# The low part of a recurrent state from a five-element prefix scan in place of a tensor_tensor_reduce

## The chip, the cores and the metric

One core of one Trainium2 chip. The metric is the device time of one execution in microseconds, as the median of several runs; the profile is of one further execution. The engines are named as in the profile: PE (TensorE matmul), PEld (TensorE weight load), DVE (VectorE), ACT (ScalarE), POOL (GpSimd), SP (SyncE).

## The reference, cut to what matters

A recurrence over 512 time steps runs for 2 sequences of 128 features, and its states go through a feed-forward layer with 8 experts, of which the router picks one for each token.

```
xp = einsum('bld,de->ble', x, Wx)                       # B, T, D = 2, 512, 128
def step(h, xt):
    h_new = tanh(xt + h @ Wh)
    return h_new, h_new
hs = scan(step, h0, xp over time)                       # h0 = cond_1024
onehot = one_hot(argmax(hs @ Wr + br), 8)
h = gelu(einsum('bsd,edh->bseh', hs, W1) + b1)          # 8 experts, 384 hidden
y = einsum('bseh,ehd->bsed', h, W2) + b2
out = x + einsum('bsed,bse->bsd', y, onehot)
```

## The kernel before, in words

Features lie on the 128 partitions. The 512 steps are cut into 16 chunks of C = 32 steps; a chunk has N = 64 tokens (2 sequences by 32 steps). Step t of chunk c has the slot s = t mod 32. While chunk c runs its recurrence, the feed-forward layer of chunk c - 1 is threaded through the same 32 slots: in each slot every engine first does its part of the recurrent step and then its share of the layer, in an order written out by hand. The last chunk's layer runs after the recurrence. Engines wait on each other by counting semaphores.

A state is held as two fp16 numbers: `hi`, and `lo`, which is (exact state - hi) times UP = 1024. One step goes so:

- TensorE (`step`, lines 509 to 528) makes an estimate of the next pre-activation in `early` from the projected input `xp16` (L518) and from `head`, the rounded exact state (L523). It then adds to the column of `pre` for this step `Wh_pair` times `hi` of the step before, twice (L511), waits for `lo_ready`, and adds `Wh_low` times `lo` (L511 again), which releases `summed`.
- ScalarE takes the tanh of that column of `pre` twice: into `state` (fp32, in PSUM, L275) and into `head` (fp16, L277). Later in the slot it takes the tanh of `early` into `hi` for the next step (L281).
- VectorE (`split_state`, L367) waits for `state` and makes `lo` from `state` and `hi` with `low_part`, a tensor_tensor_reduce. On the chip this is two instructions: the main one and a read of its accumulator into `extreme`. `extreme` is used nowhere. The semaphore `lo_ready`, for which TensorE waits, is raised by the second.

`hi` and `lo` are laid out [feature, chunk parity, sequence, step], `pre` and `xp16` in the same order, so the two columns of a step lie 32 elements apart (`columns`, lines 212 to 217), and the 64 tokens of a chunk lie side by side for the layer.

The layer of a chunk, by slots: the router's logits by three TensorE matmuls with 64 columns of `hi` or `lo` as weights (slot 0, L582 and L583); the choice of an expert on VectorE (slots 0 and 1); the choice spread over the partitions by matmuls with the identity (slots 2 and 3, L591), scaled by ScalarE (L310); masked inputs `hm_hi`, `hm_lo` on VectorE (slots 4 to 6, L414, L420); then 6 expert matmuls in each slot from 7 to 31 (L560, L570), with GELUs on ScalarE (L314, L316) and the split and masking of their results on VectorE (L367, L436, L441). For the last chunk the masks are made a second time in other banks (L599).

The next chunk's input is projected in four slots of each chunk (`project_x`, L506; S_XP, in chunk 0 S_XP0) and taken over by ScalarE into `xp16` (`take_projection`, L291; slots S_XC, S_XC0). In chunk 0 the slots also carry the splitting of the weights into fp16 pairs (L324, L328, L372).

Behind its work of a slot TensorE runs a fill, matmuls whose results nobody reads (`keep_busy`, L534); `fill_behind` (line 63) gives the number of columns for each slot.

SyncE loads the inputs in the order of its queue, x of chunk 0 first, and stores a chunk's result when `y_ready` comes. ScalarE's queue loads `Wh` and the first state.

Of the kernel before, what the change touches and what calls it, by code (L numbers as in the profile page):

```python
# [7 lines left out]
F16 = mybir.dt.float16  # L8
ACT = mybir.ActivationFunctionType

B, T, D = 2, 512, 128
E, H = 8, 384
KB = H // 128
C = 32
# [8 lines left out]
FFN_SCALE = UP * WUP  # L23

# [31 lines left out]
S_XP0, S_XC0 = (19, 22, 25, 28), 30  # L56
# [6 lines left out]
def fill_behind(c, s):  # L63

    if c == 0:
        return 320 if s in S_XP0 else 576 if s < C // 2 else 640
    if s < S_MM:
        return (512, 640, 384, 384, 576, 640, 640)[s]
    return 0 if s in S_XP else 256
# [12 lines left out]
def build(nc, head_x, head_h, xT, W1, W2, small, bias, out):  # L82
    ctx = ExitStack()
    with ctx:
# [38 lines left out]
        hi = sb("hi", [D, 2, B, C], F16)  # L123
        lo = sb("lo", [D, 2, B, C], F16)
        extreme = sb("extreme", [128, 1 + KB])
# [21 lines left out]
        state = ps("state", [128, 256, B])  # L147
# [36 lines left out]
        e_ready = sem("e_ready")  # L184
        s_ready = sem("s_ready")
# [6 lines left out]
        onehotT_ready = sem("onehotT_ready")  # L192
        mask_made = sem("mask_made")
# [13 lines left out]
        state_flat = state[:, 0:HALF * N // B, :].rearrange("p k b -> p (k b)")  # L207
# [4 lines left out]
        def columns(buf, q, s):  # L212
            if buf is pre:
                return pre[:, q, s:s + C + 1:C]
            if buf is xp16:
                return xp16[:, q, s:s + C + 1:C]
            return buf[:, q, :, s]
# [54 lines left out]
        def _(act):  # L272
            def step(t, q, s):
                act.wait_ge(summed, t + 1)
                nc.scalar.activation(state[:, 0, :], columns(pre, q, s), ACT.Tanh, scale=1 / PRE).then_inc(s_ready, 1)  # L275
# [27 lines left out]
            def ffn_slot(c, s):  # L303
                if c == LAST and s == S_MASK + 1:
                    last_masks()
# [33 lines left out]
            act.wait_ge(table_zeroed, 1)  # L339
            nc.scalar.activation(table[:, 1:2], table[:, 0:1], ACT.Gelu)  # L340
# [24 lines left out]
        def _(dve):  # L365
# [8 lines left out]
            def split_state(t, q, s):  # L374

                if t:
                    dve.wait_ge(s_ready, t + 1)
                else:
                    dve.wait_ge(h_ready, 1)
                low_part(columns(lo, q, s), state[:, 0, :], columns(hi, q, s), 0).then_inc(lo_ready, 1)  # L380

            def ffn_slot(c, q, s):
                chunk_hi = hi[:, q:q + 1, :, :].rearrange("p o b s -> p o (b s)")
                chunk_lo = lo[:, q:q + 1, :, :].rearrange("p o b s -> p o (b s)")
# [10 lines left out]
                elif s == 1:  # L395
# [6 lines left out]
                                            first[:, 0:1], None, ALU.is_equal).then_inc(onehot_ready, 1)  # L402
                if c == LAST and s == S_HM:
# [22 lines left out]
                for k in range(KB):  # L426

                    if s == S_GELU[k] + (c == LAST):
                        dve.wait_ge(g_ready, KB * c + k + 1)
                        low_part(g_lo[:, k, :], g[:, k, :], g_hi[:, k, :], 1 + k).then_inc(g_lo_ready, 1)  # L430
                    elif s == S_GELU[k] + (c < LAST):
                        if c == LAST:
                            if k == 0:
                                dve.wait_ge(mask_up_ready, 2 * c + 2)
# [30 lines left out]
            nc.vector.memset(table[:, :], 0.0).then_inc(table_zeroed, 1)  # L465
            dve.wait_ge(head_x_loaded, 16)
# [34 lines left out]
        def _(pe):  # L501
# [71 lines left out]
            def ffn_slot(c, q, s):  # L573
# [4 lines left out]
                if s == 0:  # L578
                    chunk_hi = hi[:, q, :, :].rearrange("p b s -> p (b s)")
                    chunk_lo = lo[:, q, :, :].rearrange("p b s -> p (b s)")  # L580
                    for i in range(2):
                        nc.tensor.matmul(z[0:N, 1, 64:64 + E], chunk_hi, Wr_pair[:, i, :], start=(i == 0), stop=False)  # L582
                    nc.tensor.matmul(z[0:N, 1, 64:64 + E], chunk_lo, Wr_low[:, :], start=False, stop=True)\  # L583
                      .then_inc(logits_made, 1)
                for half in range(2):
                    if s == S_MASK + half:
                        if half == 0:
                            pe.wait_ge(onehot_ready, c + 1)
                        for e in range(HALF):
                            own = onehot[:, 0, half * HALF + e:half * HALF + e + 1]  # L590
                            last = nc.tensor.matmul(mask_of(c, half)[:, e, :], own.to_broadcast([128, 128]),  # L591
                                                    ident16[:, 0:N], start=True, stop=True)
# [100 lines left out]
```

## Time and profile before

| what | us |
|---|---|
| runs: median (lowest to highest of 3) | 343.55 (342.95 to 345.67) |
| the profiled execution | 344.12 |
| its span, first to last instruction | 342.0 |
| busy in the span: PE, PEld, DVE, ACT, POOL | 333.4, 268.8, 170.3, 214.3, 1.1 |

Times in a profile are microseconds from the start of the span unless marked ns. Matmuls are pipelined and their ends are modelled, so a busy PE is not PE at its peak. An instruction's time runs until its result is written; the next one of the same engine may start before that. The granted clock is a share of TensorE's full 2.4 GHz; it has two levels here, 1.00 and 0.50 (1.2 GHz).

### The profile page before, as it was taken

The numbers are of one execution on the slowest core, as the hardware profiler recorded it, in microseconds if no ns is written. First come the engines' busy times: TensorE is split into PE (matmuls) and PEld (weight loads), VectorE is DVE, ScalarE is ACT, GpSimd is POOL, SyncE is SP. The second block draws the span as 40 slices with busy tenths as digits, with TensorE's granted clock in tenths as the row PEclk, the third lists the DMA queues.
The fourth block names the chain that finished last, engine by engine and source line by source line (L and its number), as shares of the span: only waits on it lengthen the run. The fifth ranks groups of instructions, "written<-read, shape, count | busy, mean of one in ns | idle before, by whom it ended". The sixth has DMA issues, their size and how long they took to land.

```text
span 342.0 us, 15223 instructions
## 1 busy us (share of the span) xinstructions
PE 333.4 (97%) x5931; PEld 268.8 (79%) x5931; DVE 170.3 (50%) x1439; ACT 214.3 (63%) x1713; POOL 1.1 (0%) x15
## 2 busy tenths in 40 slices
PE   5999999999999999999999999999999999999997
PEld 4788878788787887888778888887888787887886
DVE  2774544454454535545354454535545454454545
ACT  5985666566666666666566566656656566566652
POOL 1000000000000000000000000000000000000000
PEclk9967999999999999989999898999989999899989
DMA  7600000000000000000000000000000000000000
GB/s 246 234 2 2 4 6 3 4 7 3 6 5 7 2 2 8 4 6 4 2 6 5 7 2 7 3 4 7 2 7 3 4 7 3 6 3 9 2 2 10
DMA packets 4390, 5.55 MB, mean 16 GB/s; under 512 B 2656, under 2 KB 2912, under 8 KB 4320
## 3 DMA queue, kind: packets, MB, share of 16 engines
q1 hardware_dynamic: 4176, 4.53, 4.1%
q8 instruction: 46, 0.75, 0.9%
q14 instruction: 24, 0.20, 0.2%
q10 hardware_dynamic: 144, 0.07, 0.1%
HBM read 4.07 MB, written 0.52 MB: 13 GB/s over the span
## 4 chain that ended last, share of the span: by engine, by line
PE 97%; issue 1%; DMA 1%; ACT 0%; DVE 0%
PE mask L534 20%; PE early L523 20%; PE pre L511 18%; PE z L560 11%; PE y L570 11%; PE early L518 6%; PE pre L506 4%; PE pre L534 4%; PE mask L591 1%; PE z L591 1%; PE z L582 1%; DMA head_x_sb<-in_head_x_dram 1%; PE z L542 1%; PE z L603 0%; PE pre L613 0%
## 5 line engine op out<-in xcount | busy, mean ns | idle before, releaser
L281 ACT ACTIVATE hi<-early 128x2 f16<-128x2 f32 x511 | 91.2, 179 | 117.9 <-PE early L523 114.9
L367 DVE CUSTOM_DVE_ANT_0 lo<-state,hi 128x2 f16<-128x2 f32 x512 | 85.5, 167 | 156.6 <-ACT state L275 130.1
L534 PE MATMUL mask<-Wh_pair,Wh_low 128*128 128x256 f16 (+2 forms) x577 | 131.9, 281 | 0.0
L511 PE MATMUL pre<-hi,Wh_pair 128*128 128x2 f16 x1022 | 97.9, 165 | 0.0
L518 PE MATMUL early<-xp,ident_up 128*128 128x2 f16 x511 | 91.5, 179 | 0.5 <-ACT xp L291 0.5
L523 PE MATMUL early<-head,Wh_pair 128*128 128x2 f16 x510 | 88.8, 174 | 1.9
L511 PE MATMUL pre<-lo,Wh_low 128*128 128x2 f16 x511 | 90.0, 176 | 0.0
L277 ACT ACTIVATE head<-pre 128x2 f16<-128x2 f32 x511 | 87.2, 171 | 0.0
L275 ACT ACTIVATE state<-pre 128x2 f32<-128x2 f32 x512 | 81.0, 158 | 0.7 <-PE pre L615 0.7
L523 PEld LDWEIGHTS early<-head,Wh_pair 128*128 128x128 f16 x510 | 51.2, 100 | 30.8
L518 PEld LDWEIGHTS early<-xp,ident_up 128*128 128x128 bf16 x511 | 51.4, 101 | 26.2 <-issue 2.7
L511 PEld LDWEIGHTS pre<-hi,Wh_pair 128*128 128x128 f16 x1022 | 63.9, 97 | 0.0
L534 PEld LDWEIGHTS mask<-Wh_pair,Wh_low 128*128 128x128 f16 x577 | 51.5, 101 | 2.8
L570 PE MATMUL y<-gm_hi,W_pair 128*128 128x64 f16 x768 | 52.2, 193 | 0.0
L511 PEld LDWEIGHTS pre<-lo,Wh_low 128*128 128x128 f16 x511 | 49.2, 96 | 0.0
L367 DVE DVE_READ_ACCUMULATOR2_ANT extreme<- 128x1 f32 x560 | 46.4, 83 | 0.0
L560 PE MATMUL z<-hm_hi,W_pair 128*128 128x64 f16 x768 | 44.7, 192 | 0.0
L570 PEld LDWEIGHTS y<-gm_hi,W_pair 128*128 128x128 f16 x768 | 35.0, 98 | 0.0
L560 PEld LDWEIGHTS z<-hm_hi,W_pair 128*128 128x128 f16 x768 | 31.6, 97 | 0.3 <-DVE hm_hi L407 0.2
L560 PE MATMUL z<-hm_lo,W_pair 128*128 128x64 f16 x384 | 28.8, 193 | 0.2 <-DVE hm_lo L420 0.2
L570 PE MATMUL y<-gm_lo,W_pair 128*128 128x64 f16 x384 | 26.3, 192 | 0.0
L436 DVE TENSOR_TENSOR gm_hi<-mask_up,g_hi 128x512 f16<-128x512 f16 x48 | 20.1, 419 | 0.9 <-ACT g_hi L314 0.9
(84 smaller groups left out, 289.3 us busy)
## 6 DMA issues: line engine op xcount, KB each, us to landing
W_sb<-in_W_dram SPq DMA_DIRECT2D x3, 512.0 KB, 6.3
W_sb<-in_W_dram SPq DMA_DIRECT2D x6, 256.0 KB, 7.4
out_dram<-y_sb SPq DMA_DIRECT2D x16, 32.0 KB, 1.5
x_sb<-in_xT_dram SPq DMA_DIRECT2D x1, 480.0 KB, 7.8
b_sb<-in_bias_dram SPq DMA_DIRECT2D x1, 256.0 KB, 7.9
head_x_sb<-in_head_x_dram SPq DMA_DIRECT2D x1, 96.0 KB, 2.4
head_h_sb<-in_head_h_dram ACTq DMA_DIRECT2D x1, 65.0 KB, 2.5
small_sb<-in_small_dram SPq DMA_DIRECT2D x1, 8.0 KB, 7.7
```

The source lines that it names most:

```text
L275: nc.scalar.activation(state[:, 0, :], columns(pre, q, s), ACT.Tanh, scale=1 / PRE).then_inc(s_ready, 1)
L277: nc.scalar.activation(rounded, columns(pre, q, s), ACT.Tanh, scale=1 / PRE).then_inc(h_ready, 1)
L281: nc.scalar.activation(columns(hi, q, s), early[:, 0, :], ACT.Tanh, scale=1 / PRE).then_inc(e_ready, 1)
L367: return nc.vector.tensor_tensor_reduce(out=out, in0=v, in1=v_hi, scale=UP, scalar=0.0, op0=ALU.subtract, op1=ALU.max, accum_out=extreme[: ...
L436: nc.vector.tensor_tensor(gm_hi[:, k, :, :], mask_up[:, :, :], g_hi[:, k:k + 1, :].to_broadcast([128, E, N]), ALU.mult)\
L506: nc.tensor.matmul(pre[rows, q, own], Wx_up[:, rows], x_of(c)[:, own], start=(i % 2 == 0), stop=True, skip_group_check=True).then_inc(xp_m ...
L511: return nc.tensor.matmul(columns(pre, q, s), weights, state_part, start=False, stop=True, skip_group_check=True)
L518: nc.tensor.matmul(early[:, 0, :], ident_up[:, :], columns(xp16, q, s), start=True, stop=False)
L523: nc.tensor.matmul(early[:, 0, :], Wh_pair[:, 0, :], rounded, start=False, stop=True)\
L534: nc.tensor.matmul(bank[:, 2 * N:2 * N + n], Wh_low[:, :], stream[:, 0:n], start=True, stop=True)
L560: nc.tensor.matmul(z[:, k % 2, 0:N], W1_pair[:, part % 2, own], (hm_hi, hm_lo)[part // 2][:, e, :], start=(e == 0 and part == 0), stop=False)
L570: nc.tensor.matmul(y[:, 0:N], W2_pair[:, part % 2, own], (gm_hi, gm_lo)[part // 2][:, k, e, :], start=(k == 0 and e == 0 and part == 0), s ...
```

## The change

`lo` comes from one tensor_tensor_scan over five elements: with r the running value, r = hi[i] * r - state[i], from r = 1. The five elements of a step in `hi` are (hi of sequence 0, -UP, 0, hi of sequence 1, -UP), those of `state` (state of sequence 0, 0, -1, state of sequence 1, 0). So r becomes hi - state, then (state - hi) * UP, then 1 again, and the same for the second sequence: `lo` of the two sequences stands in elements 1 and 4. The constants are written once, by memsets at the start. There is no accumulator read in this instruction. (`low_part` stays for the layer's `g_lo`.)

`hi` and `lo` are now [feature, parity, step, 5]. `pre`, `xp16` and the input and output are ordered by step and then sequence, so a step's two columns of `pre` and `xp16` are adjacent, while those of `hi`, `lo` and `state` lie three elements apart. For the masked inputs ScalarE copies the 64 tokens of `hi` and of `lo` side by side (`hi_flat`, `lo_flat`, slots 0 and 1 of the next chunk), and VectorE waits for both copies in slot 4. The router's logits are made for each sequence by itself, three matmuls with 32 columns of weights. The identity is read in the new order of tokens. In the last chunk the second masks are made directly behind the first. The projections of chunk 0 move to other slots, and the fill gets other sizes.

```diff
 FFN_SCALE = UP * WUP
+SCAN = 5
+HI_AT, LO_AT = slice(0, 4, 3), slice(1, 5, 3)
 LAST = NCH - 1
...
 S_XP, S_XC = (9, 15, 21, 27), 29
-S_XP0, S_XC0 = (19, 22, 25, 28), 30
+S_XP0, S_XC0 = (19, 23, 27, 30), 31
 S_IDENT = 2
...
     if c == 0:
-        return 320 if s in S_XP0 else 576 if s < C // 2 else 640
+        return 448 if s in S_XP0 else 576 if s < C // 2 else 704
     if s < S_MM:
-        return (512, 640, 384, 384, 576, 640, 640)[s]
-    return 0 if s in S_XP else 256
+        return (384, 704, 384, 448, 640, 704, 704)[s]
+    if s == C - 1:
+        return 384
+    return 0 if s in S_XP and c < LAST else 256
 FILL_ROUTING, FILL_MASKING = 2048, 512
...
         head = sb("head", [D, B], F16)
-        hi = sb("hi", [D, 2, B, C], F16)
-        lo = sb("lo", [D, 2, B, C], F16)
-        extreme = sb("extreme", [128, 1 + KB])
+        hi = sb("hi", [D, 2, C, SCAN], F16)
+        lo = sb("lo", [D, 2, C, SCAN], F16)
+        hi_flat = sb("hi_flat", [D, 2, N], F16)
+        lo_flat = sb("lo_flat", [D, 2, N], F16)
+        extreme = sb("extreme", [128, KB])
...
-        state = ps("state", [128, 256, B])
+        state = ps("state", [128, 512])
         early = ps("early", [128, 256, B])
...
         e_ready = sem("e_ready")
+        scan_zeroed = sem("scan_zeroed")
+        state_ready = sem("state_ready")
+        scan_ready = sem("scan_ready")
         s_ready = sem("s_ready")
...
         onehotT_ready = sem("onehotT_ready")
+        flat_ready = sem("flat_ready")
         mask_made = sem("mask_made")
...
         stored = [sem(f"stored_{q}") for q in range(2)]
-        state_flat = state[:, 0:HALF * N // B, :].rearrange("p k b -> p (k b)")
+        state_flat = state[:, 0:HALF * N]
         early_flat = early[:, 0:HALF * N // B, :].rearrange("p k b -> p (k b)")
...
         def columns(buf, q, s):
-            if buf is pre:
-                return pre[:, q, s:s + C + 1:C]
-            if buf is xp16:
-                return xp16[:, q, s:s + C + 1:C]
-            return buf[:, q, :, s]
+            if buf is pre or buf is xp16:
+                return buf[:, q, s * B:(s + 1) * B]
+            return buf[:, q, s, LO_AT if buf is lo else HI_AT]
         def before(q, s):
...
                 act.wait_ge(summed, t + 1)
-                nc.scalar.activation(state[:, 0, :], columns(pre, q, s), ACT.Tanh, scale=1 / PRE).then_inc(s_ready, 1)
+                nc.scalar.activation(state[:, HI_AT], columns(pre, q, s), ACT.Tanh, scale=1 / PRE).then_inc(s_ready, 1)
                 rounded = head[:, :] if t else columns(hi, q, s)
...
             def ffn_slot(c, s):
+                for part, (own, flat, at) in enumerate(((hi, hi_flat, HI_AT), (lo, lo_flat, LO_AT))):
+                    if s == part:
+                        act.wait_ge(lo_ready, (c + 1) * C)
+                        nc.scalar.copy(flat[:, c % 2, :].rearrange("p (s b) -> p s b", b=B), own[:, c % 2, :, at])\
+                          .then_inc(flat_ready, 1)
                 if c == LAST and s == S_MASK + 1:
...
             act.wait_ge(table_zeroed, 1)
+            act.wait_ge(state_ready, 1)
             nc.scalar.activation(table[:, 1:2], table[:, 0:1], ACT.Gelu)
...
                 else:
+                    dve.wait_ge(state_ready, 1)
+                    dve.wait_ge(scan_ready, 2)
                     dve.wait_ge(h_ready, 1)
-                low_part(columns(lo, q, s), state[:, 0, :], columns(hi, q, s), 0).then_inc(lo_ready, 1)
+                nc.vector.tensor_tensor_scan(lo[:, q, s, :], hi[:, q, s, :], state[:, 0:SCAN], 1.0,
+                                             ALU.mult, ALU.subtract).then_inc(lo_ready, 1)
             def ffn_slot(c, q, s):
-                chunk_hi = hi[:, q:q + 1, :, :].rearrange("p o b s -> p o (b s)")
-                chunk_lo = lo[:, q:q + 1, :, :].rearrange("p o b s -> p o (b s)")
+                chunk_hi, chunk_lo = hi_flat[:, q:q + 1, :], lo_flat[:, q:q + 1, :]
                 if c == 0 and s == 0:
...
                                             first[:, 0:1], None, ALU.is_equal).then_inc(onehot_ready, 1)
+                if s == S_HM:
+                    dve.wait_ge(flat_ready, 2 * c + 2)
                 if c == LAST and s == S_HM:
...
                         dve.wait_ge(g_ready, KB * c + k + 1)
-                        low_part(g_lo[:, k, :], g[:, k, :], g_hi[:, k, :], 1 + k).then_inc(g_lo_ready, 1)
+                        low_part(g_lo[:, k, :], g[:, k, :], g_hi[:, k, :], k).then_inc(g_lo_ready, 1)
                     elif s == S_GELU[k] + (c < LAST):
                         if c == LAST:
-                            if k == 0:
-                                dve.wait_ge(mask_up_ready, 2 * c + 2)
                             dve.wait_ge(g_hi_ready, KB * c + k + 1)
...
             nc.vector.memset(table[:, :], 0.0).then_inc(table_zeroed, 1)
+            nc.vector.memset(state[:, 0:SCAN], 0.0).then_inc(scan_zeroed, 1)
+            dve.wait_ge(scan_zeroed, 1)
+            nc.vector.memset(state[:, 2:3], -1.0).then_inc(state_ready, 1)
+            nc.vector.memset(hi[:, :, :, LO_AT], -UP).then_inc(scan_ready, 1)
+            nc.vector.memset(hi[:, :, :, 2], 0.0).then_inc(scan_ready, 1)
             dve.wait_ge(head_x_loaded, 16)
...
                 if s == 0:
-                    chunk_hi = hi[:, q, :, :].rearrange("p b s -> p (b s)")
-                    chunk_lo = lo[:, q, :, :].rearrange("p b s -> p (b s)")
-                    for i in range(2):
-                        nc.tensor.matmul(z[0:N, 1, 64:64 + E], chunk_hi, Wr_pair[:, i, :], start=(i == 0), stop=False)
-                    nc.tensor.matmul(z[0:N, 1, 64:64 + E], chunk_lo, Wr_low[:, :], start=False, stop=True)\
-                      .then_inc(logits_made, 1)
+                    for b in range(B):
+                        rows = z[b * C:(b + 1) * C, 1, 64:64 + E]
+                        for i in range(2):
+                            nc.tensor.matmul(rows, hi[:, q, :, HI_AT.start + b * HI_AT.step], Wr_pair[:, i, :],
+                                             start=(i == 0), stop=False)
+                        last = nc.tensor.matmul(rows, lo[:, q, :, LO_AT.start + b * LO_AT.step], Wr_low[:, :],
+                                                start=False, stop=True)
+                    last.then_inc(logits_made, 1)
                 for half in range(2):
...
                             last = nc.tensor.matmul(mask_of(c, half)[:, e, :], own.to_broadcast([128, 128]),
-                                                    ident16[:, 0:N], start=True, stop=True)
+                                                    ident16[:, 0:N].rearrange("p (b s) -> p s b", b=B), start=True, stop=True)
                         last.then_inc(mask_made, 1)
-                if c == LAST and s == S_MASK + 2:
-                    for half in range(2):
-                        for e in range(HALF):
-                            own = onehot[:, 0, half * HALF + e:half * HALF + e + 1]
-                            last = nc.tensor.matmul(last_mask_copy(half)[:, e, :], own.to_broadcast([128, 128]),
-                                                    ident16[:, 0:N], start=True, stop=True)
-                        last.then_inc(mask_copy_made, 1)
+                        if c == LAST:
+                            for e in range(HALF):
+                                own = onehot[:, 0, half * HALF + e:half * HALF + e + 1]
+                                last = nc.tensor.matmul(last_mask_copy(half)[:, e, :], own.to_broadcast([128, 128]),
+                                                        ident16[:, 0:N].rearrange("p (b s) -> p s b", b=B), start=True, stop=True)
+                            last.then_inc(mask_copy_made, 1)
                 if s == S_MASK + 2:
                     nc.tensor.matmul(z[:, 1, 128:128 + N], onehot[:, :, :].rearrange("p i e -> p (i e)"),
-                                     ident16[:, 0:N], start=True, stop=True).then_inc(onehotT_made, 1)
+                                     ident16[:, 0:N].rearrange("p (b s) -> p s b", b=B), start=True, stop=True).then_inc(onehotT_made, 1)
                 for layer, k, e, part in passes_behind(s):
...
         return _np.asarray(inputs[name]).reshape(shape) if shape else _np.asarray(inputs[name])
-    x_feature = laid("x", B, NCH, C, D).transpose(3, 1, 0, 2).reshape(D, NCH, N)
+    x_feature = laid("x", B, NCH, C, D).transpose(3, 1, 2, 0).reshape(D, NCH, N)
     bias = _np.zeros((128, H + D), _np.float32)
...
     got = r.results[0]["out_0_dram"]
-    return _np.ascontiguousarray(got.reshape(D, NCH, B, C).transpose(2, 1, 3, 0).reshape(B, T, D))
+    return _np.ascontiguousarray(got.reshape(D, NCH, C, B).transpose(3, 1, 2, 0).reshape(B, T, D))
```

## Rows read from the trace of the kernel before

**Rows 1.** The page, chain that ended last, shares of the span by line.

```profile
PE mask L534 20%; PE early L523 20%; PE pre L511 18%; PE z L560 11%; PE y L570 11%; PE early L518 6%; PE pre L506 4%; PE pre L534 4%; PE mask L591 1%; PE z L591 1%; PE z L582 1%; DMA head_x_sb<-in_head_x_dram 1%; PE z L542 1%; PE z L603 0%; PE pre L613 0%
```

**Rows 2.** Timeline of one step: start us, us, engine, line, what, count.

```profile
18.05 0.16 ACT L275 ACTIVATE state<-pre 128x2 f32<-128x2 f32 x1
18.11 0.17 ACT L277 ACTIVATE head<-pre 128x2 f16<-128x2 f32 x1
...
18.17 0.42 ACT L328 ACTIVATE W_pair<-W_sb 128x256 f16<-128x256 f32 x1
18.23 0.17 DVE L367 CUSTOM_DVE_ANT_0 lo<-state,hi 128x2 f16<-128x2 f32 x1
18.32 0.08 DVE L367 DVE_READ_ACCUMULATOR2_ANT extreme<- 128x1 f32 x1
...
18.33 0.10 PEld L523 LDWEIGHTS early<-head,Wh_pair 128*128 128x128 f16 x1
...
18.38 0.19 PE L511 MATMUL pre<-hi,Wh_pair 128*128 128x2 f16 x2
18.46 0.10 PEld L511 LDWEIGHTS pre<-lo,Wh_low 128*128 128x128 f16 x1
...
18.68 0.16 ACT L275 ACTIVATE state<-pre 128x2 f32<-128x2 f32 x1
```

**Rows 3.** L275 alone: all, 30.0:149.4, then windows (us, busy, clock, DMA share, GB/s).

```profile
L275 ACT ACTIVATE state<-pre x512: 157/157/174, 4.5 to 332.1; 128x2 f32<-128x2 f32 x171
...
L275 ACT ACTIVATE state<-pre x188: 157/157/165, 29.9 to 149.0; 128x2 f32<-128x2 f32 x188
...
19.70:30.00 10.30, 2.36 (x15) 0.50 0.01 2
...
149.40:152.90 3.50, 0.81 (x5) 0.51 0.06 14
```

**Rows 4.** Groups by form on DVE, ACT: busy us, mean ns | idle before us.

```profile
L367 DVE CUSTOM_DVE_ANT_0 lo<-state,hi 128x2 f16<-128x2 f32 x512 | 85.5, 167 | 156.6 <-ACT state L275 130.1 <-ACT hi L277 0.8
L367 DVE DVE_READ_ACCUMULATOR2_ANT extreme<- 128x1 f32 x560 | 46.4, 83 | 0.0
...
L372 DVE SCALAR_TENSOR_TENSOR W_pair<-W_sb,W_pair 128x256 f16<-128x256 f32 x24 | 10.1, 419 | 0.0
...
L393 DVE SCALAR_TENSOR_TENSOR cand<-logit,top,desc 64x8 f32<-64x8 f32 x16 | 3.5, 219 | 0.6
...
L397 DVE TENSOR_REDUCE first<-cand 64x1 f32<-64x8 f32 x16 | 2.4, 147 | 0.0
...
L372 DVE SCALAR_TENSOR_TENSOR Wr_pair<-small_sb,Wr_pair 128x8 f16<-128x8 f32 x1 | 0.2, 163 | 0.0
...
L281 ACT ACTIVATE hi<-early 128x2 f16<-128x2 f32 x511 | 91.2, 179 | 117.9 <-PE early L523 114.9
L277 ACT ACTIVATE head<-pre 128x2 f16<-128x2 f32 x511 | 87.2, 171 | 0.0
```

**Rows 5.** Timeline after the recurrence: from an ordinary DVE result to TensorE.

```profile
333.44 0.23 DVE L400 TENSOR_SCALAR onehot<-cand,first 64x16 bf16<-64x16 f32 x1
...
333.72 0.17 PEld L591 LDWEIGHTS mask<-ident,onehot 128*128 128x128 bf16 x4 [0.26 <-DVE onehot L400]
```

**Rows 6.** Timeline of a step with project_x (slot 21 of a chunk).

```profile
100.65 0.17 ACT L277 ACTIVATE head<-pre 128x2 f16<-128x2 f32 x1
...
100.92 0.10 PEld L523 LDWEIGHTS early<-head,Wh_pair 128*128 128x128 f16 x1
```

**Rows 7.** Timeline of a slot 0 with the logits.

```profile
87.11 0.14 PEld L582 LDWEIGHTS z<-Wr_pair,hi 128*64 128x64 f16 x2
...
87.29 0.17 ACT L277 ACTIVATE head<-pre 128x2 f16<-128x2 f32 x1
...
87.31 0.39 PE L534 MATMUL mask<-Wh_pair,Wh_low 128*128 128x256 f16 x2
...
87.53 0.10 PEld L523 LDWEIGHTS early<-head,Wh_pair 128*128 128x128 f16 x1
```

## The prediction

> **What bounds the kernel now.** I read the chain of waits first: of the lines it names all but 1% are TensorE's, fills, FFN passes and the matmuls of the recurrence [rows 1]. TensorE's rows are of little help alone, because the fills exist to keep it occupied, so the next view was the order of time in one step. There the reader sees a closed loop [rows 2]. ScalarE writes `state` at 18.05 (0.16); VectorE starts `lo` at 18.23 and reads its accumulator until 18.32 + 0.08 = 18.40; TensorE loads `Wh_low` for the `lo` matmul at 18.46; the next `state` starts at 18.68. Period 0.63 us. All else fits inside: `head` ends at 18.11 + 0.17 = 18.28, its `early` matmul loads at 18.33, both `hi` matmuls are issued from 18.38 on, and TensorE then waits for `lo`. A step is thus bound by the latency of this loop, and its VectorE part, from the start of `lo` to the load of `Wh_low`, is 18.46 - 18.23 = 0.23 us of it.
>
> There are 512 `state` instructions, the first at 4.5 and the last at 332.1 us; between 30.0 and 149.4 us 188 of them lie from 29.9 to 149.0, which is 119.1 / 187 = 0.637 us a step [rows 3]. 511 such steps are 325.5 of the 327.6 us; the other 2.1 us are mostly the stretches at the lower clock (1.2 GHz, granted 0.50): one of 10.3 us from 19.7, and six of 3.4 us like that at 149.4 [rows 3]. The profiled execution took 344.12 us, 342.0 of it span; the median of the runs shown is 343.55, or 0.57 less. Sums below are made against 344.12 and carried over at the end.
>
> **The change, part by part.**
>
> *The VectorE part of the loop.* Removed from each step: `lo` as a two-element reduce (167 ns) and the accumulator read (83 ns, overlapping; it ends with it within the rounding) [rows 4]. The read is what releases TensorE. Added: one scan over five elements. No scan is in the trace. By form the nearest row is the f32-and-f16-to-f16 SCALAR_TENSOR_TENSOR on 128x8 with no accumulator, 163 ns; the same operation on 256 elements is 419, so an element costs 256 / 248 = 1.03 ns, and 5 elements would be 160 [rows 4]. Below, the shortest reading VectorE operation is the 64x8 TENSOR_REDUCE, 147 ns; above, the same width with a per-partition operand, 219 [rows 4]. A nearer upper value: the 2-element `lo` itself plus eight more element times, 167 + 8 = 175. I take 163. The release may also be shorter: after the accumulator read TensorE's load starts 0.06 later [rows 2], after an ordinary operation, `onehot`, 333.72 - 333.67 = 0.05 later [rows 5]; bounds 0 to -10 ns, taken -5. So 168 + 59 becomes 163 + 54: -10 ns a step (bounds -31 to +51).
>
> The loop advances one element after the other, and a rule speaks against it: the Trainium skill's page "DVE: opcode table, instruction layouts, handler registers and perf-mode slots", section 6 (Datapath and trigger behaviour), says the built-in scan feeds a result back to an earlier stage and runs at half throughput. No row here shows a scan. By that rule five elements would take ten element times, 168 instead of 163 as an estimate, and the sum below would lose 5 x 440 = 2.2 us of its gain.
>
> *Layout.* `state` is now written in PSUM with a stride of three elements, `pre` read and written side by side. ScalarE's `hi` (strided out, packed in) has a mean of 179 ns, `head` (packed out, strided in) 171 [rows 4]: bounds -8 to +8, taken +1, since only the write to PSUM differs. The matmul into adjacent columns: bounds -10 to +10, taken 0. Net of the loop: -9 ns.
>
> *Which steps gain.* Not all. In a step with `project_x` TensorE comes late by itself: `head` ends at 100.82 and its matmul loads at 100.92, 0.10 later instead of 0.05 [rows 6]. That is 4 slots in 14 chunks, 56 steps. Slot 0 (15 steps) is as late: `head` ends at 87.46, the load is at 87.53 [rows 7]. 511 - 71 = 440 steps x 9 ns = -4.0 us.
>
> *Logits in slot 0.* Three load-and-matmul pairs become six. A pair follows the one before by 0.14 - 0.11 = 0.03 us; from the third (about 87.17) to the fill at 87.31 it is 0.14, so going over to another width costs some 0.1 [rows 7]. The fill there falls from 512 to 384 columns; two 256-column matmuls lie 0.39 - 0.28 = 0.11 apart [rows 7], so 128 columns give back 0.05. Per slot 3 x 0.03 - 0.05 = +0.04, or +0.14 if the second half of the rows is one more change of width; TensorE has no room there, so it shows. Taken +0.05 x 15 = +0.75 us (bounds +0.5 to +2.1).
>
> *Packed copies.* 32 ScalarE copies of 128x64, two a chunk. Slot 0 and 1 hold nothing else on ScalarE; in the step shown a 128x256 copy of 0.42 (18.17) lies between `head` and the next `hi` and the step keeps its 0.63 [rows 2]. Cost nothing; without that cover each would push `hi` back by up to 0.25. Their wait for `lo_ready` is on a `lo` which the `state` ahead of it in the queue already needed; behind it stand `hi` and the next `state`. VectorE's wait for `flat_ready` comes three slots after the copies; behind it stand `hm_hi` and the next `lo`.
>
> *Masks and the end.* The 64-column mask matmuls now read the identity in another order: 0 to +0.03 us in slot 2, taken +0.1 us in all. After the recurrence, six logits pairs (+0.1) stand against mask copies that are made four matmuls earlier (-0.1): 0, bounds -0.15 to +0.2. The five memsets and ScalarE's wait for them lie before the first load arrives, which is itself in the chain [rows 1]: 0. No DMA is moved, added or removed.
>
> *Fill.* More columns in most routing slots, in slot 31, in chunk 0 and around its projections. At 2.4 GHz 704 columns are about 0.30 us and there is room until the next `early` matmul (from 18.46 to the one of the following step is some 0.5), so no step grows. What the low stretches cost together is at most 1.9 us of the 2.1. Whether more columns end them no row here can show; they keep TensorE occupied for longer before each of them, and I take two thirds of the cost back: -1.3 us. The other bound: they stay, and 64 more columns at 1.2 GHz (0.05 us) lengthen some 40 steps, +2.1 us.
>
> **Sum:** -4.0 + 0.75 + 0.1 - 1.3 = -4.45, so 344.12 becomes 339.7 and the median 343.55 becomes 339.1 us.
>
> **Rivals.**
>
> 1. *The scan ends no sooner than what it replaces* (169 to 176 ns). For: a small write is no cheaper here, 2 elements 167 ns against 163 for 8 [rows 4]; a serial operation has reason to be slower. Against: one instruction instead of two. The loop then gives -5 to +3 ns; with -1.3 for the clock and +0.85 for slot 0 and masks the time is 341 to 345, at 173 ns 343.
>
> 2. *The scan is much shorter*, near the 147 of TENSOR_REDUCE. The loop loses 21 + 4 = 25 ns, x 440 = 11 us; with the rest 332. The next bound then is `head` through its matmul, which leaves room: load at 18.33 and last `hi` matmul about 18.41, 0.05 ahead of `lo`. Against: only a reduce with one result runs so short.
>
> 3. *Slower: the scan is the long step.* One instruction whose latency is multiplied by 511. Price 0.51 us for each ns. It breaks even at 172 + 1 = 173 ns and costs over 1% from 180 ns on. For: the 219 ns of a small VectorE operation with an operand per partition [rows 4], and no row of a scan. At 190 ns: +9 us, 352; at 219 it would be 367. Against: its constant is an immediate, as in the 163 ns row.
>
> 4. *The change does its work but the clock does not come back.* Slots with 704 columns then run longer at 1.2 GHz; the loop's -4.0 and +0.85 stay, +2.1 is added: 342.5, no difference that shows.
>
> **How the numbers follow.** The forecast (scan 155 to 168 ns, most of the clock regained) 0.40; rival 2 0.16; rival 1 0.20; rival 4 0.07; rival 3 0.17. A measurement of this kernel can tell about 1%, 3.4 us, from no change. Faster by more: forecast and rival 2, 0.55, less a little for its upper edge and plus a little from rival 1; within: 0.28; slower: rival 3, 0.17. The forecast's own range is 336.5 to 341.5. To hold 8 in 10 the range takes rival 2's end, 332, and of rival 3 only its start, 347.
>
> **What would show it.** Right: one VectorE instruction per step of 158 to 168 ns, no accumulator read after it, the load of `Wh_low` some 0.22 after its start, full-clock steps of about 0.628 us, and fewer stretches at 0.50. Wrong: a scan of 175 ns or more, `state` well above 157, slot-0 steps above 0.75 us, low-clock steps of 0.72, or `hi` starting late in slots 0 and 1 because of the copies.

## The result, and the profile after

The changed kernel takes 339.56 us (median of 4 runs, 339.24 to 339.73) against 343.71 for the kernel before beside it: ratio 0.987, 95% interval [0.985, 0.989] (ratios are of means over runs, so a quotient of two medians can differ in the third decimal). Predicted were 339.1, between 332 and 347. The profiled execution took 339.43 us, 337.6 of it span; before it was 344.12 and 342.0.

The views print hundredths of a microsecond. Where a sentence gives a time to the nanosecond, it is a median over the records' own times: of all steps, or, for a slot, of that slot in chunks 2 to 14. A step is the time from one start of `state` to the next; the release is the time from the end of `lo` (without its accumulator read) to the start of the load of `Wh_low`.

The row of the granted clock over the span (page after, 40 slices in tenths) comes first, since it is a term of the sum:

```profile
PEclk9999999999999999999999999999999999999999
```

No slice is below 9; the stretches at 0.50 [rows 3] are gone. Next the groups by form on VectorE and ScalarE, which answer to [rows 4]:

```profile
L399 DVE TENSOR_TENSOR_SCAN lo<-hi,state 128x5 f16<-128x5 f16 x512 | 85.6, 167 | 153.9 <-ACT state L286 126.2 <-ACT hi L288 0.9
...
L292 ACT ACTIVATE hi<-early 128x2 f16<-128x2 f32 x511 | 90.3, 177 | 112.0 <-PE early L548 107.3
L288 ACT ACTIVATE head<-pre 128x2 f16<-128x2 f32 x511 | 87.0, 170 | 0.0
```

The scan takes 167 ns, exactly what the reduce took, not the 163 forecast. The accumulator read of every step is gone from VectorE. One line alone, `state`, gives the length of the recurrence (duration min/median/max, first and last start):

```profile
L286 ACT ACTIVATE state<-pre x512: 157/157/176, 4.5 to 327.4; 128x2 f32<-128x2 f32 x171
```

From the first `state` to the last it is 327.4 - 4.5 = 322.9 us against 327.6 [rows 3]; from the last to the end of the span 10.2 us against 342.0 - 332.1 = 9.9. Now the timeline of one step, which answers to [rows 2], a slot 0 with the logits [rows 7], the masks of slots 2 and 3, and those after the recurrence [rows 5]:

```profile
17.94 0.16 ACT L286 ACTIVATE state<-pre 128x2 f32<-128x2 f32 x1
...
18.13 0.17 DVE L399 TENSOR_TENSOR_SCAN lo<-hi,state 128x5 f16<-128x5 f16 x1
...
18.35 0.10 PEld L536 LDWEIGHTS pre<-lo,Wh_low 128*128 128x128 f16 x1
...
18.57 0.16 ACT L286 ACTIVATE state<-pre 128x2 f32<-128x2 f32 x1
...
85.49 0.16 PEld L608 LDWEIGHTS z<-Wr_pair,hi 128*32 128x32 f16 x4
...
85.72 0.34 PE L559 MATMUL mask<-Wh_pair,Wh_low 128*128 128x256 f16 x2
...
86.95 0.42 PE L619 MATMUL mask<-ident,onehot 128*128 128x64 bf16 x4
...
87.34 0.41 PE L619 MATMUL z<-ident,onehot 128*128 128x64 bf16 x4
...
329.06 0.42 PE L619 MATMUL mask<-ident,onehot 128*128 128x64 bf16 x4
```

The loop has the same order as before; from the start of `lo` to the load of `Wh_low` it is 18.35 - 18.13 = 0.22. In nanoseconds: `lo` 167 (167 before), its end to the load 53 (60), start to load 221 (227), load to the next `state` 218 (220). The median step in slots without masks or a projection is 627 against 635, so 8 ns are won: 6 by the earlier release, 2 behind the load. Slot 0 takes 627 too. Slots 2 and 3 take 668 and 642 instead of 635: they hold the mask matmuls, of which four now take 0.42 us. Before they took 0.29, as this line of its timeline shows:

```profile
333.73 0.29 PE L591 MATMUL mask<-ident,onehot 128*128 128x64 bf16 x4
```

**Where the 4.69 us of the two profiled executions lie.** The 32 slot medians add up to 20.383 us a chunk before and 20.205 after: 16 x -0.178 = -2.85 us. In it stand 440 x -8 ns = -3.5, slot 0 with 15 x -8 ns = -0.1, and the masks with 15 x (41 + 15) ns = +0.84. The recurrence is 4.7 us shorter, so -1.9 us remain for the lower clock of before and for chunk 0. Behind the recurrence +0.3, outside the span (2.1 us before, 1.8 after) -0.3. Sum -4.7.

### The profile page after: what moved, and what is told of

Read it like the earlier page. It is cut to its first block, busy times and chain, and to the rows that moved or that the text cites. A ratio compares the mean times of both kernels' runs of the same rounds, so it can differ in the third digit from the quotient of the medians.

```text
span 337.6 us, 14898 instructions
## 1 busy us (share of the span) xinstructions
PE 330.0 (98%) x5998; PEld 265.9 (79%) x5998; DVE 168.6 (50%) x931; ACT 216.0 (64%) x1745; POOL 1.1 (0%) x15
## 4 chain that ended last, share of the span: by engine, by line
PE 97%; DMA 1%; ACT 0%; issue 0%; DVE 0%
PE early L548 21%; PE mask L559 19%; PE pre L536 17%; PE z L585 11%; PE y L595 11%; PE early L543 5%; PE pre L531 4%; PE pre L559 3%; PE mask L619 2%; PE z L619 1%; PE z L608 1%; DMA head_x_sb<-in_head_x_dram 1%; PE z L567 1%; PE z L630 0%; PE pre L640 0%
## 5 line engine op out<-in xcount | busy, mean ns | idle before, releaser
L399 DVE TENSOR_TENSOR_SCAN lo<-hi,state 128x5 f16<-128x5 f16 x512 | 85.6, 167 | 153.9 <-ACT state L286 126.2
L559 PE MATMUL mask<-Wh_pair,Wh_low 128*128 128x256 f16 (+3 forms) x596 | 129.0, 268 | 0.0
L536 PE MATMUL pre<-hi,Wh_pair 128*128 128x2 f16 x1022 | 96.7, 164 | 0.0
L543 PE MATMUL early<-xp,ident_up 128*128 128x2 f16 x511 | 89.3, 175 | 0.7 <-ACT xp L302 0.5
L548 PEld LDWEIGHTS early<-head,Wh_pair 128*128 128x128 f16 x510 | 49.2, 96 | 31.2
L543 PEld LDWEIGHTS early<-xp,ident_up 128*128 128x128 bf16 x511 | 49.2, 96 | 25.8 <-issue 0.6
L559 PEld LDWEIGHTS mask<-Wh_pair,Wh_low 128*128 128x128 f16 x596 | 50.8, 98 | 1.7
L461 DVE TENSOR_TENSOR gm_lo<-mask_one,g_lo 128x512 f16<-128x512 f16 x48 | 19.9, 415 | 0.1
```

Source lines behind the costliest of these rows:

```text
L399: nc.vector.tensor_tensor_scan(lo[:, q, s, :], hi[:, q, s, :], state[:, 0:SCAN], 1.0, ALU.mult, ALU.subtract).then_inc(lo_ready, 1)
L461: nc.vector.tensor_tensor(gm_lo[:, k, :, :], mask_one[:, :, :], g_lo[:, k:k + 1, :].to_broadcast([128, E, N]), ALU.mult)\
L536: return nc.tensor.matmul(columns(pre, q, s), weights, state_part, start=False, stop=True, skip_group_check=True)
L543: nc.tensor.matmul(early[:, 0, :], ident_up[:, :], columns(xp16, q, s), start=True, stop=False)
L548: nc.tensor.matmul(early[:, 0, :], Wh_pair[:, 0, :], rounded, start=False, stop=True)\
L559: nc.tensor.matmul(bank[:, 2 * N:2 * N + n], Wh_low[:, :], stream[:, 0:n], start=True, stop=True)
```

## The experiments

Each ratio is against the kernel before on the same chip, whose median there was between 344.05 and 344.64 us.

**1. The changed kernel with the old fill.**

```diff
-S_XP0, S_XC0 = (19, 23, 27, 30), 31
+S_XP0, S_XC0 = (19, 22, 25, 28), 30
-        return (384, 704, 384, 448, 640, 704, 704)[s]
-    if s == C - 1:
-        return 384
+        return (512, 640, 384, 384, 576, 640, 640)[s]
```

> The changed kernel with the fill sizes and the projection slots of chunk 0 as they were before. Theory (the new fill, not the shorter step, keeps the clock): several stretches at 0.50 come back, the full-clock step stays 0.627 us, time about 341.5 us (339.6 + 1.9). Rival (the shorter step alone keeps TensorE occupied enough): granted clock stays near 1.00 throughout, time about 339.6.

Measured: 342.66, ratio 0.994 [0.992, 0.996]; median step 628. The stretches at 0.50 come back, as the table by windows shows (us, then busy time and count of PE, PEld, DVE, ACT, POOL, then granted clock, DMA share, GB/s):

```profile
38.00:45.00 7.00, 6.99 (x136) 5.60 (x134) 2.73 (x15) 4.04 (x35) 0.00 (x0) 1.00 0.01 2
45.00:52.00 7.00, 7.00 (x105) 5.89 (x103) 3.51 (x22) 4.08 (x34) 0.00 (x0) 0.51 0.02 5
```

In the second window the clock is at its lower level (1.2 GHz). The two windows hold different slots, so their counts of matmuls don't compare; the same slots one chunk earlier, at full clock (25 to 32 us), hold 124 matmuls where 105 run here. Five chunks have such a stretch of 6.8 us and are 0.76 us longer for it (20.99 against 20.23), 3.8 us in all, twice the 1.9 that the expectation took over from the kernel before. It is the fill that keeps the clock, not the new step. Slot 0 is 651 here and 627 with 384 columns of fill: the six logits pairs do cost room, and the smaller fill gives it back.

**2. The kernel before with the new fill** (the same lines the other way round).

> The kernel before with only the fill sizes and the projection slots of the change; lo stays a two-element reduce with its accumulator read, in the old layout. Theory: the stretches at 0.50 go, the step stays 0.635 us, time about 343.7 - 1.9 = 341.8 us. Rival (the fill needs the shorter step to work, or is paid for by longer steps): 343 to 344.

Measured: 342.03, 0.993 [0.991, 0.995]; no stretch below full clock, step 634. The fill alone is worth 0.007 x 344.6 = 2.4 us, over half of the whole change's 0.013; the rest of the change, with the old fill, is the 0.006 of experiment 1.

**3. The changed kernel with the reduce and its accumulator read in the scan's place.**

```diff
-                nc.vector.tensor_tensor_scan(lo[:, q, s, :], hi[:, q, s, :], state[:, 0:SCAN], 1.0,
-                                             ALU.mult, ALU.subtract).then_inc(lo_ready, 1)
+                low_part(columns(lo, q, s), state[:, HI_AT], columns(hi, q, s), KB).then_inc(lo_ready, 1)
```

> The changed kernel with the two-element reduce and its accumulator read in place of the scan, on the new layout. Theory (the loop gained because TensorE is no longer released by an accumulator read): from the start of lo to the load of Wh_low 0.227 to 0.230 us again instead of 0.221, step 0.635, clock near 1.00, time about 339.6 + 0.5 x 7.5 = 343.3 us. Rival (the loop gained by adjacent columns in pre, or by the packing of hi): step 0.627 to 0.630, time 339.6 to 341.

Measured: 341.71, 0.993 [0.990, 0.995]. The release is back at 59 ns. But the reduce takes 163 ns in five of eight steps and 167 in three, so a step is 629 or 634, between the theory and its rival. The new layout thus helps a two-element instruction by itself, which the theory did not have; experiments 9 and 10 take that up.

**4. The kernel before with `lo` as one plain subtract.** The factor 1024 moves from `lo` to the weights and masks that meet it; layout and fill stay as before.

```diff
-                low_part(columns(lo, q, s), state[:, 0, :], columns(hi, q, s), 0).then_inc(lo_ready, 1)
+                nc.vector.tensor_tensor(columns(lo, q, s), state[:, 0, :], columns(hi, q, s), ALU.subtract)\
+                  .then_inc(lo_ready, 1)
```

> The kernel before, old layout and old fill, with lo as one plain two-element subtraction: lo is kept without its factor 1024, and Wh_low, Wr_low and the mask that meets lo are scaled to fit. Theory (any single VectorE instruction without accumulator read gives the gain): from the end of lo to the load of Wh_low 0.053 us instead of 0.060, step about 0.628, stretches at 0.50 as before or fewer, time 340.0 to 341.0 us. Rival (only the scan is quick here): step 0.634 to 0.637, 343.5.

Measured: 342.93, 0.995 [0.993, 0.997]; `lo` 167 ns, release 53, step 629 to 630. The step came out as expected, the time did not. The recurrence is 2.5 us shorter (325.1 against 327.6), but the stretch behind it takes 11.2 us instead of 9.9: with the old fill the clock still falls, here also from 326.0 to 332.9, and the moved factor makes one `hm_lo` behind the recurrence 0.69 us long instead of 0.42. A plain subtract wins the release as the scan does.

**5 and 6. The changed kernel again, and with the identity's 64 columns cast in the order in which the masks read them.**

```diff
-                    nc.vector.tensor_copy(ident16[:, :], ident[:, :]).then_inc(idents_cast, 1)
+                    nc.vector.tensor_copy(ident16[:, 0:N].rearrange("p (s b) -> p s b", b=B),
+                                          ident[:, 0:N].rearrange("p (b s) -> p s b", b=B)).then_inc(idents_cast, 1)
...
-                                                    ident16[:, 0:N].rearrange("p (b s) -> p s b", b=B), start=True, stop=True)
+                                                    ident16[:, 0:N], start=True, stop=True)
```

> The changed kernel unaltered, for comparison on the same chip with the runs beside it: 0.987 of the kernel before, step 0.627 us, slot 2 about 0.668, slot 3 about 0.642.

> The changed kernel with the identity's 64 columns put into the order of the tokens once, when it is cast, so that the mask matmuls read it side by side. Theory (slots 2 and 3 and the masks after the recurrence are longer because a 64-column matmul reads its moving operand with jumps): the four mask matmuls of a slot take 0.29 us instead of 0.42, slot 2 0.627 to 0.630, slot 3 0.627 to 0.630, 15 x 0.055 = 0.8 us less in the slots and some 0.3 us less at the end: about 1.1 us faster than the changed kernel. Rival (the slots are longer because of the fuller fill): slots 2 and 3 stay at 0.668 and 0.642, only the end gains, 0.3 us.

Measured on one chip: 339.25 (0.985 [0.982, 0.987]) and 337.9 (0.981 [0.978, 0.984]), 1.35 us less. The timeline of the second shows the same matmuls:

```profile
86.73 0.29 PE L620 MATMUL mask<-ident,onehot 128*128 128x64 bf16 x4
...
87.08 0.28 PE L620 MATMUL z<-ident,onehot 128*128 128x64 bf16 x4
```

Four take 0.29 instead of 0.42, and slots 2 and 3 take 626 and 624 ns. The mask term is shown, with its cause: the columns that TensorE read 32 numbers apart. Slots 2 and 3 lose 59 ns in 15 chunks, 0.9 us, and the stretch behind the recurrence goes from 10.3 to 9.8 us.

**7. A scan along 37 numbers;** the 32 more are zeros.

```diff
-        hi = sb("hi", [D, 2, C, SCAN], F16)
+        hi = sb("hi", [D, 2, C, LONG], F16)
...
-                nc.vector.tensor_tensor_scan(lo[:, q, s, :], hi[:, q, s, :], state[:, 0:SCAN], 1.0,
+                nc.vector.tensor_tensor_scan(lo[:, q, s, :], hi[:, q, s, :], state[:, 0:LONG], 1.0,
```

> The changed kernel with 37 elements in each scan instead of 5; the 32 further ones are zeros. Theory from the element time of the three-operand row (1.03 ns): the scan takes 167 + 33 = 200 ns and the kernel some 17 us more, 356 us. Rival (the scan runs at half throughput, two element times for each): 167 + 66 = 233 ns, some 34 us more, 373 us.

Measured in one run: 378.28 us, 5 us over the rival's 373, at a mean granted clock of 0.841. The length of the instruction is what counts here; its group by form:

```profile
L400 DVE TENSOR_TENSOR_SCAN lo<-hi,state 128x37 f16<-128x37 f16 x512 | 118.8, 232 | 165.2 <-ACT state L287 145.6 <-ACT hi L289 1.1
```

232 - 167 = 65 ns for 32 numbers, 2.03 ns each against 1.03 for the row that the prediction priced it by. The theory of one element time a number fell.

**8. `hi` and `lo` side by side and a plain subtract.** The two numbers of a step lie next to each other, in the order of the steps: no constants, no packed copies, three logits pairs as before, the identity read as it lies; the new fill, with the projections of chunk 0 in their old slots. The factor 1024 moves as in experiment 4.

```diff
-        hi = sb("hi", [D, 2, C, SCAN], F16)
-        lo = sb("lo", [D, 2, C, SCAN], F16)
+        hi = sb("hi", [D, 2, N], F16)
+        lo = sb("lo", [D, 2, N], F16)
...
-                nc.vector.tensor_tensor_scan(lo[:, q, s, :], hi[:, q, s, :], state[:, 0:SCAN], 1.0,
-                                             ALU.mult, ALU.subtract).then_inc(lo_ready, 1)
+                nc.vector.tensor_tensor(columns(lo, q, s), state[:, 0:B], columns(hi, q, s), ALU.subtract)\
+                  .then_inc(lo_ready, 1)
```

> lo as one plain two-element subtraction without its factor 1024, the weights and masks that meet it scaled to fit; hi and lo ordered by step and then sequence without constants between, so no copies, three logits matmuls, the identity as it is; fill of the change; projections of chunk 0 in their old slots. Theory (what counts is one instruction without accumulator read on adjacent elements, and the new fill): step 0.626 to 0.630, slots 2 and 3 like the others, clock near 1.00, 0.984 of the kernel before, about 1 us faster than the changed kernel. Rival (the scan is the quicker instruction): step 0.630 to 0.636, as fast as the changed kernel or slower.

Measured: 334.88, 0.972 [0.969, 0.975], 4.4 us under the changed kernel on the same chip; step 620. By form:

```profile
L381 DVE TENSOR_TENSOR lo<-state,hi 128x2 f16<-128x2 f32 x512 | 81.7, 160 | 151.8 <-ACT state L276 123.6 <-ACT hi L278 0.8
```

The same subtract that took 167 ns across 32 numbers takes 160 side by side, and the release stays at 53.

**9. That kernel with the scaled reduce and its accumulator read,** and **the changed kernel with a plain subtract in the scan's place** (on one chip; the lines that make `lo` change as in experiments 3 and 8, and in the second the factor 1024 moves as in experiment 4). The second keeps the changed kernel's six logits pairs.

> The packed kernel (hi and lo side by side in step order, three logits matmuls) with the scaled reduce and its accumulator read back in the plain subtract's place. Theory (a reduce is followed by an accumulator read, and lo's reader is let go by that, 6 ns later than by a single instruction): step 626 to 627 ns against 620 of the packed subtract, the load of Wh_low 59 ns behind lo's end, the reduce itself 160 ns; 440 steps x 6 ns = 2.6 us, so ratio 0.979 to 0.981 against 0.972, about 337.6 us. Rival (with hi and lo side by side the read costs nothing, and the whole gain of the packed kernel is its layout): step 620 ns, ratio 0.972, 334.9 us.

> The changed kernel (its hi and lo in its own scan layout, with its four logits matmuls) with one plain subtract of two elements in the scan's place and no factor 1024. Theory (what a step won over the kernel before came from leaving the accumulator read out, and the scan itself gives nothing beyond that): lo 161 to 167 ns by its position, release 53 ns, step 623 to 627 ns against 627 of the change, ratio 0.980 to 0.985. Rival (the scan is what shortens the step): step 630 ns or more, ratio 0.988 or more.

Measured: 338.7, 0.984 [0.983, 0.986], and 338.91, 0.985 [0.983, 0.987]. The groups by form of the first:

```profile
L368 DVE CUSTOM_DVE_ANT_0 lo<-state,hi 128x2 f16<-128x2 f32 x512 | 81.7, 160 | 151.1 <-ACT state L276 122.9 <-ACT hi L278 0.8
L368 DVE DVE_READ_ACCUMULATOR2_ANT extreme<- 128x1 f32 x560 | 46.4, 83 | 0.0
```

Reduce and subtract both take 160 ns, and yet the step is 628 instead of 620: the release is 61 against 53. The read costs 8 ns here, a little more than expected; the ratio lies 0.0126 above experiment 8's, 4.3 us of 344, and 8 ns x 511 are 4.1. In the second the subtract has a mean of 164 ns (163 in five steps of eight, 167 in three), a step is 623 or 628, and its ratio is that of the changed kernel (0.987 and 0.985 in its two measurements). The scan adds nothing to what leaving the read out brings.

**10. Rows of 16 bytes instead of 10,** for the strided subtract of experiment 9 and for the scan (on one chip).

```diff
-        hi = sb("hi", [D, 2, C, SCAN], F16)
-        lo = sb("lo", [D, 2, C, SCAN], F16)
+        hi = sb("hi", [D, 2, C, 8], F16)
+        lo = sb("lo", [D, 2, C, 8], F16)
```

> subtract_stride3 with the rows of hi and lo widened from five numbers (10 bytes) to eight (16 bytes); its two numbers a row stay three apart. In subtract_stride3 the subtract took 163 ns in five of every eight steps and 167 in the steps 1, 4 and 6 of eight, and hi 174 to 175 ns in five and 178 to 179 in the steps 1, 3 and 6. Theory (those are the steps in which the two numbers of a 10-byte row fall into two different 16-byte lines, and a second line costs 4 ns): hi 174 ns and lo 163 ns in every step, steps 623 to 624 ns in all slots that are not held by the masks or a projection, so 1.5 ns less a step on average and 0.7 us less in all, 338.2 us. Rival (the two values come from something else that alternates, such as the fill): both values stay, step 627 to 628.

> The changed kernel with the rows of hi and lo widened from five numbers (10 bytes) to eight (16 bytes); the scan still runs along five. Theory (a second 16-byte line costs an instruction 4 ns): hi 174 ns in every step instead of 174 or 178, off the path; the scan, 165 to 169 ns by step before, the same in every step at 165, step 625 to 626 ns, 338.6 us. Rival (the scan's length is set by its ten element times alone): 167 in every step, 627 ns, no change.

Measured: 338.4, 0.983 [0.979, 0.988], and 341.33, 0.989 [0.984, 0.994]. Groups by form of the first, on VectorE, ScalarE and TensorE's loads:

```profile
L399 DVE TENSOR_TENSOR lo<-state,hi 128x2 f16<-128x2 f32 x512 | 83.3, 163 | 153.6 <-ACT state L286 126.5 <-ACT hi L288 0.9
...
L292 ACT ACTIVATE hi<-early 128x2 f16<-128x2 f32 x511 | 89.1, 174 | 113.4 <-PE early L554 111.0
...
L614 PEld LDWEIGHTS z<-Wr_pair,hi 128*32 128x32 f16 x64 | 3.3, 146 | 0.6 <-DVE lo L399 0.4
```

`hi` is 174 and the subtract 161 to 163 in every position: the 4 ns in three steps of eight went with the second 16-byte line. Most steps are 622 to 624, as expected. But slot 0 grows to 656, because the logits' loads of `hi`, now 16 bytes from column to column, have a mean of 146 ns where the changed kernel's had 125. 32 ns in 15 chunks are 0.5 us, about half of what the other slots gain; the expected 0.7 us less can't be told from none by the two ratios, 0.983 [0.979, 0.988] and 0.985. The scan is 167 in every position: lines don't set its length, so that expectation of 165 missed. It lost time with the slower slot 0 (660) and with stretches at the lower clock, which came back in that kernel (mean granted clock 0.975 in the profiled run; the one run of four at full clock took 339.6, as long as the changed kernel).

## Why the prediction was right, and where it was not

**The bound** was right: a loop of latencies, in which nanoseconds on VectorE are multiplied by the steps. A few nanoseconds of release or of `lo` moved the whole time where the clock stayed at its upper level (experiments 8 and 9: 8 ns a step, 4 us).

**The VectorE part of the loop: right sum, wrong source.** The step gained 8 ns, forecast -9. The scan's 163 was wrong: 167. The row that it was priced by, a SCALAR_TENSOR_TENSOR on 8 elements, has an element time of 1.03 ns; a scan's is 2.03 (experiment 7). The rule weighed against the change, that the scan runs at half throughput (the Trainium skill, "DVE: opcode table, instruction layouts, handler registers and perf-mode slots", section 6), agrees with that 2.03, and its estimate of 168 lies nearer than my 163. In exchange the release gave 6 to 7 ns instead of 5, and the layout gave 2 instead of costing 1: from the load of `Wh_low` to the next `state` it is 218 to 219 ns in the kernels with `pre` in the new order and 220 in the three with the old one. Rival 1's premise, a scan that ends no sooner than what it replaces, thus held (167 against 167), 2 ns below the range that it named; its price did not, as what shortened the step is the read left out (6 to 8 ns, experiments 3, 4 and 9). So 440 x -8 = -3.5 us stand for the -4.0 forecast.

**Which steps gain.** Project steps stayed at 639 to 643, as forecast. Slot 0 was the mistake: [rows 7] show TensorE late by itself, but `lo` and its read ended later still, at 87.58, and the load for it came the usual 0.06 behind them:

```profile
87.41 0.17 DVE L367 CUSTOM_DVE_ANT_0 lo<-state,hi 128x2 f16<-128x2 f32 x1 [0.47 <-ACT state L275]
87.50 0.08 DVE L367 DVE_READ_ACCUMULATOR2_ANT extreme<- 128x1 f32 x1
...
87.64 0.10 PEld L511 LDWEIGHTS pre<-lo,Wh_low 128*128 128x128 f16 x1
```

The steps of slot 0 took 635 ns before, like all others. The term "+0.05 x 15" (+0.75 us) was -0.1: from the first logits load to the first fill matmul it is 85.72 - 85.49 = 0.23 us for six pairs against 87.31 - 87.11 = 0.20 for three, so three pairs more cost 0.03 instead of 0.09 and more, and the smaller fill gave that back (experiment 1). A median step by slot would have shown it.

**Masks and the end** were forecast at +0.1 and 0, and are +0.84 and +0.3: the largest miss. "0 to +0.03 us in slot 2" priced the whole row of four matmuls; each of them takes some 30 ns more ((0.42 - 0.29) / 4), and slot 2 has no room. With the identity in order the miss goes, 1.35 us (experiment 6).

**The clock** was forecast at -1.3 and gave some -1.9 (what remains of the recurrence's 4.7; chunk 0 is in it): all stretches went, not two thirds. Experiments 1, 2 and 4 show the fill as the cause, whatever `lo` is. The margin is thin: the kernel with rows of 16 bytes and the scan has the same fill, and stretches at the lower clock came back in it. Why there and not in the profile of its subtract twin, which has one run of four at 0.98, stays open.

**Copies** were rightly priced at nothing: slots 0 and 1 take 627 like the rest.

**The sum** of -4.45 met -4.69 because the masks' and the end's +1.0 us against the forecast and the loop's +0.5 were made up by slot 0 (-0.85), the clock (-0.6) and the time outside the span (-0.3). That the total came out is partly luck: slot 0 and the masks were each wrong by more than 0.7 us. Two bounds of the working are off and change nothing in it: 15 x 0.04 for slot 0 is +0.6, not +0.5, and by the sum's own terms rival 1's 169 to 176 ns give -3 to +4 ns, not -5 to +3.

**The other rivals.** A scan near 147 ns, one of 173 or more, and a clock that doesn't come back are all excluded by the rows above.

## What to carry to other kernels

In a loop of latencies, look at what releases the next engine, not only at the longest instruction: leaving out an accumulator read was the whole gain of the change on VectorE, and a plain subtract had it without constants, copies or a new operation. Before counting a slot as late, look at its step times: an engine may be late and still not be last. An operand's new order is priced at every reader of it: the layout that the scan needed made four mask matmuls 0.42 us long instead of 0.29, and a logits load of `hi` 125 ns for 32 columns instead of 110 for 64.

## What the hardware showed that I had not expected

- Two 2-byte results of one instruction cost 160 ns (VectorE) and 172 (ScalarE) side by side, 163 and 174 three numbers apart within one 16-byte line, 167 and 178 in two lines. With 10-byte rows the slow steps are exactly those whose pair falls into two lines, if the buffers start on one: 1, 3 and 6 of eight for `hi`, whose pair starts at the row, and 1, 4 and 6 for `lo`, whose pair starts two bytes on; rows of 16 bytes take them away (experiment 10). In VectorE's 3 ns between side by side and three apart `state`, which it reads, goes from adjacent to three apart as well, so they are not the result's alone. On TensorE, reading columns each of which lies in another line than the one before went with 0.42 us instead of 0.29 for four 64-column matmuls, and with 146 ns instead of 125 for a 32-column load. The Trainium skill states such lines ("Advanced Engine Details and Errata", SBUF Cachelines: 16 bytes, a penalty where each access goes to another line), and these runs agree: 4 ns for the second line on both engines. It would have spoken against the masks' new order ahead of time. The 2 ns of ScalarE between side by side and three apart lie within one line and are not of that rule.
- The instruction behind a reduce with an accumulator read is released 6 to 8 ns later (59 to 61 ns behind the reduce's end) than behind a single instruction (53), though the read ends within the rounding of the reduce [rows 2].
- A scan's element takes 2.03 ns: (232 - 167) / 32, from experiment 7.
